# Twenty-five eigenvalue squarings copied back by ScalarE and VectorE in turn, the trace taken beside them

## The chip, the cores and the metric

The kernel runs on one core of one Trainium2 chip. The metric is the device time of one execution in microseconds (us); the median of several executions counts. A profiled execution of the kernel before is at hand, with a trace of every instruction. In names and rows PE is TensorE, PEld its weight loads, ACT ScalarE, DVE VectorE, POOL GpSimd and SP the engine that issues the large transfers.

## The reference

One layer on 128 graphs of 128 nodes with 256 features: a graph block, then a mixture of eight experts. Cut to what matters here:

```python
x = x + _L0_gnn_ref(_layernorm(x), adj, adj, ...)
x = x + _L0_ffn_ref(_layernorm(x), ...)

def _L0_gnn_ref(x, L, adjacency, ...):
    eig = jnp.linalg.eigvalsh(L)
    lam_max = eig[-1] + 1e-08
    L_norm = 2.0 * L / lam_max - jnp.eye(N)
    xp = jnp.einsum('mn,bnf->bmf', L_norm, x)
    h = relu(_layernorm(xp @ Wc + bc, g1, be1)); x1 = h + x
    ...  # attention of 4 heads over adjacency, layernorm, gelu MLP, layernorm
```

`L_norm` is one 128x128 matrix for all graphs, and nothing of the graph block can start before the largest eigenvalue is known.

## The kernel before

**The eigenvalue.** The kernel scales A + A^T into a matrix `sq`, squares it 25 times on PE, and reads the largest eigenvalue off the result. Each squaring is one product `s*s` in f32 from `sq[:, i % 2]` into a bank of `D2` (L1303, which PE runs as two instructions), and a copy of the bank back into `sq[:, (i + 1) % 2]` by DVE (L899), which the next product waits for (`eig_dve`). Every fourth squaring is divided by its trace so that f32 does not overflow: DVE takes the diagonal's sums (L893), PE adds them over the partitions with a product with ones (L1306), DVE takes the reciprocal (L896), and the copy back multiplies by it (L897). After the last squaring two sums (L903, L905), one more product with ones (L1310) and six small DVE operations give `LT`, the normalised matrix (L918, `lt_ready`).

**What else DVE does there.** Between the squarings DVE works off small jobs, at places given by three tuples of squaring numbers: the low halves of six weights (`split_lo`, L812, at squarings 4, 6, 8, 10, 12, 15), six bias rows in two f16 parts (`split_bias`, L836 to L841, at 14, 16, 18), and the statistics of the first group of graphs (`first_group`, L819 to L863, at 20 and 22). ACT makes the high halves of the weights (L619) as they land, then loads the table set for exp and ln, and takes the roots and the whitening of the first group (L746 to the end of its prologue).

**The pipeline.** Then the graph block runs over 32 groups of four graphs, as a software pipeline of one body (`tick`) for each engine: 10 ticks unrolled, 22 ticks in a loop of 11 rounds, 7 ticks to drain. The order of the work on each engine is written out by hand in `tick`; engines meet by semaphores. PE begins with `mix_graph` (L1340), which needs `LT`. After it the experts run over blocks of 256 rows (two passes).

Of the kernel before, what the change touches and what calls it, by code (L numbers as in the profile page):

```python
# [15 lines left out]
P = 128  # L16
# [3 lines left out]
NORM_EVERY = 4  # L20
# [57 lines left out]
def pipeline(eng, count, depth, tick, first, start=0, step=2, slot=None):  # L78
# [3 lines left out]
    for u in range(start, start + first):  # L82
        tick(Group(eng, u))
# [5 lines left out]
    for u in range(start + count, start + count + depth - 1):  # L89
        tick(Group(eng, u))  # L90
# [16 lines left out]
def build_program(nc, x, adj, Wc, bc, g1, be1, Wq, Wk, Wv, Wo, bo, g2, be2, W1, b1, W2, b2, g3, be3,  # L107
# [30 lines left out]
    with ctx:  # L138
# [146 lines left out]
        EIG_DVE = 3 + SQUARINGS + SQUARINGS // NORM_EVERY  # L285
# [11 lines left out]
        eig_act = sem("eig_act")  # L297
        lt_ready = sem("lt_ready")
# [226 lines left out]
        def _(pool):  # L525
# [64 lines left out]

            pool.wait_ge(w_loaded[1], 16 * 11)
            pipeline(pool, NG, 8, tick, 10)
# [21 lines left out]
        def _(act):  # L614
            act.wait_ge(eig_dve, 1)
            act.activation(sabs[:, :], S2[:, :], ACT.Abs, accum_out=tiny[:, 0:1]).then_inc(eig_act, 1)
            for n, (_, _, hi, _) in enumerate(JOBS):
                act.wait_ge(stage_loaded[n], 32 if n == 5 else 16)
                act.activation(hi, staged(n), ACT.Copy, scale=WS).then_inc(stage_hi, 1)  # L619
# [26 lines left out]
            def tick(u):  # L646
                m0, m1, m2, m3, m4, m5, m6, m7, m9 = (u.back(k) for k in (0, 1, 2, 3, 4, 5, 6, 7, 9))
                if m4.active(NG):
                    act.wait_ge(root_step[2], m4.n(0, 2, 1))
# [73 lines left out]
                if m5.active(NG):  # L723
                    act.wait_ge(f1_done[1], m5.n(1))
                    gelus(D2, 1).then_inc(hid_ready[1], 1)
                    load_tables(EXP_LN)
# [11 lines left out]
                if m0.active(NG):  # L738
                    act.wait_ge(stats_step[1], m0.n(0, 2, 2))
                    act.activation(lnv[:, 1], mv[:, 1, :, 1], ACT.Ln, bias=eps[:, 1:2]).then_inc(root_step[1], 1)  # L740
                    act.wait_ge(root_step[1], m0.n(0, 2, 1))
                    act.activation(root0[:, 1], lnv[:, 1], ACT.Exp, scale=-0.5).then_inc(root_step[1], 1)

            load_tables(EXP_LN)
            act.wait_ge(stats_step[0], 2)
            act.activation(lnv[:, 0], mv[:, 0, :, 1], ACT.Ln, bias=eps[:, 0:1]).then_inc(root_step[0], 1)  # L746
            act.wait_ge(root_step[0], 1)
            act.activation(root0[:, 0], lnv[:, 0], ACT.Exp, scale=-0.5).then_inc(root_step[0], 1)
            act.wait_ge(refine_step[0], 4)
            whiten(x0[:, 0], x_in[:, 0], shifts[:, 0], rstd[:, 0]).then_inc(x0_ready, 1)  # L750
            act.wait_ge(lt_ready, 1)
            pipeline(act, NG, 8, tick, 10)
# [35 lines left out]
        def _(dve):  # L788
# [8 lines left out]
            pe_n, jobs = [0], iter(range(len(JOBS)))  # L797
            SPLIT_AT, BIAS_AT, FIRST_AT = (4, 6, 8, 10, 12, 15), (14, 16, 18), (20, 22)
# [5 lines left out]
            def split_lo():  # L804

                n = next(jobs, None)
                if n is None:
                    return
# [22 lines left out]
            def split_bias(i, r):  # L831

                dve.wait_ge(w_loaded[1], 16 * 11)
                if i == BIAS_2:
# [4 lines left out]
                for c in range(2):  # L839
                    link(dve.tensor_scalar(bias_h[:, i, c * D:(c + 1) * D], rows[:, r], WS, None, ALU.mult))  # L840
                    dve.scalar_tensor_tensor(out=bias_h[HD:P, i, c * D:(c + 1) * D], in0=rows[HD:P, r], scalar=WS,  # L841
                                             in1=bias_h[HD:P, i, c * D:(c + 1) * D], op0=ALU.mult,
                                             op1=ALU.subtract).then_inc(bias_ready, 1)
# [38 lines left out]
            for i in range(SQUARINGS):  # L882
                if i in SPLIT_AT:
                    split_lo()
                elif i in BIAS_AT:
                    split_bias(BIAS_AT.index(i), (BO, B2, BC)[BIAS_AT.index(i)])
# [689 lines left out]
```

## Time and profile before

| | us |
|---|---|
| median of 3 runs (1886.35 to 1890.64) | 1889.01 |
| the profiled execution | 1889.58 |
| its span in the trace | 1887.7 |
| first squaring's product starts | 8.71 |
| last squaring's product starts | 48.17 |
| `LT` ends, `mix_graph` starts | 52.10, 52.15 |
| loop of the pipeline, one tick | 37.5 |
| PE, DVE, ACT, POOL busy | 1713.2, 1614.9, 1450.0, 817.8 |

Read it by stages: the first 52 us are the eigenvalue, up to about 330 the pipeline fills, to about 1160 it loops, to about 1365 it drains, and the rest is the experts. The shares of busy time over the whole span say nothing of the first stage.

### The profile page before, as it was taken

The numbers are of one execution on the slowest core, as the hardware profiler recorded it, in microseconds if no ns is written. First come the engines' busy times: TensorE is split into PE (matmuls) and PEld (weight loads), VectorE is DVE, ScalarE is ACT, GpSimd is POOL, SyncE is SP. The second block draws the span as 40 slices with busy tenths as digits, with TensorE's granted clock in tenths as the row PEclk, the third lists the DMA queues.
The fourth block names the chain that finished last, engine by engine and source line by source line (L and its number), as shares of the span: only waits on it lengthen the run. The fifth ranks groups of instructions, "written<-read, shape, count | busy, mean of one in ns | idle before, by whom it ended". The sixth has DMA issues, their size and how long they took to land.

```text
span 1887.7 us, 45766 instructions
## 1 busy us (share of the span) xinstructions
PE 1713.2 (91%) x13212; PEld 1314.0 (70%) x13213; DVE 1614.9 (86%) x4918; ACT 1450.0 (77%) x3532; POOL 817.8 (43%) x665
## 2 busy tenths in 40 slices
PE   5578999999999999999999999987089999899996
PEld 3466777777777777777777777664067787777775
DVE  4457799999999999999999999876668888788886
ACT  1267889988988898889888988866178898666664
POOL 0010214353334333443444344445546666666665
PEclk9889999999999999999999999998589999999998
DMA  5212234543444344444444443434555555577774
GB/s 130 48 40 59 59 69 110 127 102 92 112 119 103 95 115 113 103 102 112 110 105 105 109 109 89 92 89 115 143 143 176 173 171 162 154 225 229 231 232 120
DMA packets 349754, 231.00 MB, mean 122 GB/s; under 512 B 221291, under 2 KB 332909, under 8 KB 349552
## 3 DMA queue, kind: packets, MB, share of 16 engines
q1 hardware_dynamic: 323568, 162.54, 36.4%
q0 software_dynamic: 26112, 67.55, 10.2%
q8 instruction: 37, 0.61, 0.1%
q14 instruction: 37, 0.30, 0.1%
HBM read 99.49 MB, written 84.38 MB: 97 GB/s over the span
## 4 chain that ended last, share of the span: by engine, by line
PE 55%; DVE 27%; issue 8%; ACT 5%; DMA 2%; POOL 1%; DVEq 0%; SPq 0%; ACTq 0%; POOLq 0%
PE D L1543 10%; PE D L1349 10%; PE D L1525 10%; PE D L1359 9%; DVE st L819 6%; DVE oneh L937 3%; PE D L1511 3%; PE D L1387 3%; PE D L1402 3%; DVE shifts L1053 3%; PE D L1374 2%; DMA tT<-tr 2%; DVE xps L922 2%; DVE hb L1031 2%; DVE mv L825 1%
## 5 line engine op out<-in xcount | busy, mean ns | idle before, releaser
L560 POOL TENSOR_TENSOR prob<-prob,rinv 128x1024 f32<-128x1024 f32 x64 | 131.5, 2055 | 609.2 <-DVE rinv L1047 570.5
L566 POOL DMA_INDIRECT choice_rows<-row_out,slot_now x256 | 284.5, 1111 | 244.5 <-DVE row_out L1181 181.2
L1543 PE MATMUL D<-m_w,prob 128*128 x1728 | 222.4, 276 | 17.9 <-issue 13.5
L1349 PE MATMUL D<-w_f,hid 128*128 128x256 f32 x1024 | 228.6, 382 | 0.0
L1349 PEld LDWEIGHTS D<-w_f,hid 128*128 128x128 f32 x1024 | 196.5, 192 | 30.6 <-issue 0.6
L1543 PEld LDWEIGHTS D<-m_w,prob 128*128 128x128 f16 x1728 | 157.2, 98 | 78.0 <-issue 50.3
L601 POOL DMA_INDIRECT partial_sums<-x,idx x144 | 162.6, 1129 | 101.8 <-DVE x L1271 63.8
L623 ACT ACTIVATE prob<-prob,nmx 128x128 f32<-128x128 f32 x512 | 197.6, 393 | 4.8 <-DVE nmx L972 4.7
L601 POOL DMA_INDIRECT out_dram<-x,idx x144 | 160.0, 1111 | 89.9 <-DVE x L1271 49.3
L771 ACT ACTIVATE prob<-D,m_b 128x256 f16<-128x256 f32 x288 | 121.0, 471 | 92.1 <-PE D L1525 90.7
L1359 PE MATMUL D<-x2s,w_f 128*128 128x512 f16 x768 | 179.0, 384 | 4.4 <-DMA x2s<-x2r 4.4
L1359 PE MATMUL D<-x1s,w_qkv 128*128 128x512 f16 x768 | 170.9, 379 | 0.0
L1260 DVE SCALAR_TENSOR_TENSOR x<-D,m_b 128x512 f32<-128x512 f32 x144 | 99.5, 691 | 41.5 <-issue 39.6
L1359 PEld LDWEIGHTS D<-x2s,w_f 128*128 128x128 f16 x768 | 73.3, 98 | 87.7 <-DVE zb L994 5.1
L1359 PEld LDWEIGHTS D<-x1s,w_qkv 128*128 128x128 f16 x768 | 73.0, 97 | 83.3
L1250 DVE TENSOR_TENSOR prob<-hid,prob 128x512 f16<-128x512 f32 x144 | 100.1, 695 | 25.5 <-ACT hid L771 22.2
L771 ACT ACTIVATE hid<-D,m_b 128x256 f32<-128x256 f32 x288 | 121.2, 480 | 0.0
L1349 PE MATMUL D<-w_o,oT 128*128 128x256 f32 x512 | 115.7, 379 | 0.0
L1525 PE MATMUL D<-x2s,m_w 128*128 128x256 f16 x864 | 107.7, 274 | 5.5 <-DVE x2s L1244 5.5
L1525 PE MATMUL D<-x1s,m_w 128*128 128x256 f16 x864 | 108.3, 275 | 0.6 <-issue 0.5
L1349 PEld LDWEIGHTS D<-w_o,oT 128*128 128x128 f32 x512 | 97.3, 190 | 16.2
L1402 PE MATMUL D<-pT,v 128*64 128x128 f32 x1024 | 101.2, 279 | 3.3 <-ACT pT L718 2.4
(279 smaller groups left out, 4279.8 us busy)
## 6 DMA issues: line engine op xcount, KB each, us to landing
x_in<-in_x_dram SPq DMA_DIRECT2D x32, 512.0 KB, 5.2
x_res<-in_x_dram SPq DMA_DIRECT2D x32, 512.0 KB, 4.7
row_out<-choice_rows SPq DMA_DIRECT2D x36, 260.0 KB, 2.8
row_out<-choice_rows SPq DMA_DIRECT2D x36, 258.0 KB, 3.2
x<-choice_rows SPq DMA_DIRECT2D x18, 260.0 KB, 2.9
x<-choice_rows SPq DMA_DIRECT2D x18, 258.0 KB, 2.8
hb<-partial_sums SPq DMA_DIRECT2D x18, 256.0 KB
yb<-partial_sums SPq DMA_DIRECT2D x18, 256.0 KB
```

The lines of the kernel that those rows point to most:

```text
L560: return pool.tensor_tensor(prob[:, jj], prob[:, jj], rinv[:, jj].unsqueeze(2).to_broadcast([P, 8, P]), ALU.mult)
L566: pool.indirect_dma_start(out=slots[k], in_=row_out[:, g.par(), j, FROM[k]:FROM[k] + WIDTH[k]], in_offset=None, out_offset=bass.IndirectOf ...
L601: pool.indirect_dma_start(out=(partial, out_rows)[part], in_=y_out[b.off % NY][:, j, :], in_offset=None, out_offset=bass.IndirectOffsetOnA ...
L623: last = act.activation(prob[:, jj, i], prob[:, jj, i], ACT.Exp, bias=nmx[:, jj, i:i + 1], scale=float(1 / np.sqrt(HD)), accum_out=rsum[:, ...
L771: last = act.activation(dst[:, m, 0:BLK], D1[:, b.par() * 512 + m * BLK:b.par() * 512 + (m + 1) * BLK], ACT.Gelu, bias=m_b1[:, ds(e * KC + ...
L819: last = dve.bn_stats(st[:, k, j], src[:, j])
L1250: dve.tensor_tensor(hS[:, b.par(), 1], hid[:, 2 * b.par():2 * b.par() + 2, 0:BLK], hS[:, b.par(), 0], ALU.subtract).then_inc(mh_lo, 1)
L1349: last = pe.matmul(bank[:, j * D:(j + 1) * D], lhs[:, c, j * P:(j + 1) * P], w[:, c], start=False, stop=(j % 2 == 1 and c == chunks - 1))
L1359: last = pe.matmul(bank[:, m * GT:(m + 1) * GT], w[:, a, c, col + m * P:col + (m + 1) * P], parts[:, b, c], start=(n == 0), stop=(n == len ...
L1402: last = pe.matmul(bank[r * HD:(r + 1) * HD, col:col + P], v[:, g.par(), 2 * jj + j, h * HD:(h + 1) * HD], pT[:, r * 4 + j * 2 + m], start ...
L1525: last = pe.matmul(D1[:, b.par() * 512 + m * BLK:b.par() * 512 + (m + 1) * BLK], m_w[:, 0, a, ds(e * ES + c * D + m * P, P)], tS[b.par()][ ...
L1543: last = pe.matmul(D2[:, b.par() * 512 + j * D:b.par() * 512 + (j + 1) * D], hS[:, b.par(), p, c, j * P:(j + 1) * P], m_w[:, 1, a, ds(e * ...
```

## The change

The copies of the squarings alternate: the result of an even squaring is copied by DVE into `sq[:, 1]`, that of an odd one by ACT into `sq[:, 0]`. From squaring 2 on DVE takes the trace sums from the copied even result, PE multiplies them with ones behind the next odd squaring, and DVE multiplies the even result two squarings later by the square of the reciprocal. So there are eleven trace products instead of six. The small jobs of DVE move to `between(i)` behind each even squaring, in another order (the first group's statistics first); ACT's jobs move between its copies. The products with `be2` that give `f_b1` stand ahead of the last trace product. Apart from that, DVE and ACT lose waits in the pipeline: the tick is written out three times (fill, loop, drain), and 14 waits of DVE and 3 of ACT are left out of the loop's tick. All other instructions of the ticks keep their order.

```diff
-            for i in range(SQUARINGS):                       # DVE
-                if i in SPLIT_AT:
-                    split_lo()
...
-                pe_step()
-                src, dst = D2[:, (i % 2) * 512:(i % 2) * 512 + P], sq[:, (i + 1) % 2]
-                if i % NORM_EVERY == NORM_EVERY - 1:
...
+            for i in range(0, SQUARINGS, 2):
+                src, dst = D2[:, 0:P], sq[:, 1]
+                if i >= 4:
+                    dve.wait_ge(trace_done, i // 2 - 1)
                     link(dve.reciprocal(tiny[:, 6:7], D3[:, 256:257]))
+                    link(dve.tensor_tensor(tiny[:, 7:8], tiny[:, 6:7], tiny[:, 6:7], ALU.mult))
+                dve.wait_ge(squared, i + 1)
+                if i >= 4:
+                    dve.tensor_scalar(dst, src, tiny[:, 7:8], tiny[:, 7:8], ALU.mult, ALU.mult).then_inc(even_ready, 1)
                 else:
+                    dve.tensor_copy(dst, src).then_inc(even_ready, 1)
+                if 2 <= i < SQUARINGS - 1:
+                    dve.wait_ge(even_ready, i // 2 + 1)
+                    dve.tensor_tensor_reduce(sabs[:, :], dst, ident[:, :], 1.0, 0.0, ALU.mult, ALU.add,
+                                             tiny[:, 5:6]).then_inc(trace_part, 1)
+                between(i)
...
+            def between(i):
+                if i == 0:
+                    first_group(0)
+                elif i == 2:
+                    split_lo(0)
+                elif i == 4:
+                    first_group(1)
+                elif i <= 12:
+                    split_lo((i - 4) // 2)
+                elif i == 14:
+                    split_lo(5)
+                    split_bias(BIAS_O, BO, 0)
+                elif i == 16:
+                    split_bias(BIAS_O, BO, 1)
+                elif i == 18:
+                    split_bias(BIAS_2, B2, 0)
+                elif i == 20:
+                    split_bias(BIAS_2, B2, 1)
+                    split_bias(BIAS_C, BC, 0)
+                elif i == 22:
+                    split_bias(BIAS_C, BC, 1)
...
+            split_hi(0)                                      # ACT
             load_tables(EXP_LN)
+            HI_AFTER = {5: (1, 2), 7: (3,), 9: (4,), 11: (5,)}
+            for i in range(1, SQUARINGS, 2):
+                act.wait_ge(squared, i + 1)
+                act.activation(sq[:, 0], D2[:, 512:512 + P], ACT.Copy).then_inc(odd_ready, 1)
+                if i == 1:
+                    first_root()
+                for n in HI_AFTER.get(i, ()):
+                    split_hi(n)
+                if i == 13:
+                    first_whiten()
...
+                if i % 2:                                    # PE
+                    pe.wait_ge(even_ready, i // 2 + 1)
+                elif i:
+                    pe.wait_ge(odd_ready, i // 2)
+                pe.matmul(D2[:, (i % 2) * 512:(i % 2) * 512 + P], s, s, start=True, stop=True).then_inc(squared, 1)
+                if i % 2 and i >= 3:
+                    pe.wait_ge(trace_part, i // 2)
+                    pe.matmul(D3[:, 256:257], ones[:, :], tiny[:, 5:6], start=True, stop=True).then_inc(trace_done, 1)
...
                 if m2.active(NG):                            # DVE, the loop's tick, one of the 14 places
-                    dve.wait_ge(exp_done[0], m2.n(1))
                     dve.reciprocal(rinv[:, 0], rsum[:, 0]).then_inc(rinv_ready[0], 1)
```

PE's queue in the squarings, before: four squarings that each wait for DVE, then the trace product (`D<-tiny,ones`; `hb` holds `sq`).

```order
L1303 MATMUL D<-hb 128x128 [waits eig_dve] x4
L1306 MATMUL D<-tiny,ones 128x1 [waits eig_dve]
L1303 MATMUL D<-hb 128x128 [waits eig_dve] x4
L1306 MATMUL D<-tiny,ones 128x1 [waits eig_dve]
L1303 MATMUL D<-hb 128x128 [waits eig_dve] x4
```

The same place on PE after the change (`even_ready` comes from DVE, `odd_ready` from ACT, `trace_part` from DVE).

```order
L1849 MATMUL D<-hb 128x128 [waits odd_ready]
L1849 MATMUL D<-hb 128x128 [waits even_ready]
L1852 MATMUL D<-tiny,ones 128x1 [waits trace_part]
L1849 MATMUL D<-hb 128x128 [waits odd_ready]
L1849 MATMUL D<-hb 128x128 [waits even_ready]
L1852 MATMUL D<-tiny,ones 128x1 [waits trace_part]
```

A trace product now stands behind every odd squaring, ahead of the next even one in PE's queue, and the waits of the squarings themselves go to DVE and ACT in turn.

DVE's queue around a normalised squaring, before: the sums (L893), the reciprocal, the scaled copy, then one split of a weight and two plain copies.

```order
L893 ISA hb,tiny<-D,ident 128x128 [waits eig_pe]
L893 ISA tiny 128x1
L896 RECIPROCAL tiny<-D 128x1 [waits eig_pe]
L897 TENSOR_SCALAR hb<-D,tiny 128x128 [waits table_step]
L812 SCALAR_TENSOR_TENSOR w_qkv<-hid,w_qkv 128x512 [waits stage_hi]
L899 COPY hb<-D 128x128 [waits eig_pe] x2
```

The same part of DVE's queue after the change, one even squaring and the scaled copy of the next.

```order
L1016 TENSOR_SCALAR hb<-D,tiny 128x128 [waits squared,table_step]
L1022 ISA hb,tiny<-hb,ident 128x128 [waits even_ready]
L1022 ISA tiny 128x1
L916 SCALAR_TENSOR_TENSOR w_qkv<-hid,w_qkv 128x512 [waits stage_hi]
L1012 RECIPROCAL tiny<-D 128x1 [waits trace_done]
L1013 TENSOR_TENSOR tiny<-tiny 128x1 [waits table_step]
L1016 TENSOR_SCALAR hb<-D,tiny 128x128 [waits squared,table_step]
```

The scaled copy comes first, the sums and the small job after it, and the reciprocal of the trace stands ahead of the next even copy instead of between a product and its copy.

ACT's queue ahead of the pipeline, before (`lnv`, `root` and `x` belong to the first group).

```order
L619 ACTIVATE w_c<-hid 128x512 [waits stage_loaded0]
L619 ACTIVATE w_qkv<-hid 128x512 [waits stage_loaded1]
L619 ACTIVATE w_qkv<-hid 128x512 [waits stage_loaded2]
L619 ACTIVATE w_qkv<-hid 128x512 [waits stage_loaded3]
L619 ACTIVATE w_f<-zb 128x1024 [waits stage_loaded4]
L619 ACTIVATE w_rs<-w_r 128x16 [waits stage_loaded5]
L636 ACT_TABLE_LOAD
L746 ACTIVATE lnv<-mv,eps 128x4 [waits stats_step0]
L748 ACTIVATE root<-lnv 128x4 [waits root_step0]
L642 ACTIVATE x<-x_in,shifts,rstd 128x256 [waits refine_step0]
```

The same queue after the change, from its table load to the first group's whitening.

```order
L656 ACT_TABLE_LOAD
L853 ACTIVATE hb<-D 128x128 [waits squared]
L840 ACTIVATE lnv<-mv,eps 128x4 [waits stats_step0]
L842 ACTIVATE root<-lnv 128x4 [waits root_step0]
L853 ACTIVATE hb<-D 128x128 [waits squared] x2
L639 ACTIVATE w_qkv<-hid 128x512 [waits stage_loaded1]
L639 ACTIVATE w_qkv<-hid 128x512 [waits stage_loaded2]
L853 ACTIVATE hb<-D 128x128 [waits squared]
L639 ACTIVATE w_qkv<-hid 128x512 [waits stage_loaded3]
L853 ACTIVATE hb<-D 128x128 [waits squared]
L639 ACTIVATE w_f<-zb 128x1024 [waits stage_loaded4]
L853 ACTIVATE hb<-D 128x128 [waits squared]
```

Twelve copies (L853) now stand in ACT's queue, and the weight splits, the roots and the whitening stand behind one or another of them.

## Rows read from the trace of the kernel before

**Rows 1.** The page's first line.

```profile
span 1887.7 us, 45766 instructions
```

**Rows 2.** One stretch: us, then busy us (instructions) of PE, PEld, DVE, ACT, POOL; PEclk; DMA.

```profile
8.70:52.15 43.45, 24.63 (x88) 16.70 (x89) 22.97 (x88) 6.91 (x12) 0.00 (x0) 1.00 0.41 106
```

**Rows 3.** Chain that ended last, 8.7 to 52.15 us, shares by line.

```profile
by line: PE D L1303 37.3%; DVE hb L899 12.7%; PE D L1306 8.3%; issue 6.2%; DVE bias_h L841 5.8%; DVE hb L897 4.9%; DVE hb L893 4.0%; DVE bias_h L840 3.8%; DVE st L819 3.0%; DVE w_f L812 2.6%; DVE tiny L896 2.5%; PE D L1310 1.3%; DVE mv L825
```

**Rows 4.** Timeline: start us, us, engine, line, op, out<-in, count, [idle before <-releaser].

```profile
8.71 0.80 PE L1303 MATMUL D<-hb 128*128 128x128 f32 x2 [1.16 <-DVE hb L881]
9.54 0.29 DVE L899 COPY hb<-D 128x128 f32<-128x128 f32 x1 [0.89 <-PE D L1303]
...
9.89 0.80 PE L1303 MATMUL D<-hb 128*128 128x128 f32 x2 [0.38 <-DVE hb L899]
...
12.25 0.80 PE L1303 MATMUL D<-hb 128*128 128x128 f32 x2 [0.38 <-DVE hb L899]
...
13.44 0.59 PE L1306 MATMUL D<-tiny,ones 128*128 128x1 f32 x2 [0.39 <-DVE tiny L893]
...
14.27 0.35 DVE L897 TENSOR_SCALAR hb<-D,tiny 128x128 f32<-128x128 f32 x1
...
14.67 0.80 PE L1303 MATMUL D<-hb 128*128 128x128 f32 x2 [0.65 <-DVE hb L897]
```

**Rows 5.** Timeline, one pile of small jobs on DVE (some left out).

```profile
33.15 0.41 DVE L836 TENSOR_TENSOR rows<-rows 128x256 f32<-128x256 f32 x1
...
34.66 0.29 DVE L840 TENSOR_SCALAR bias_h<-rows 128x256 f16<-128x256 f32 x1
...
35.44 0.29 DVE L899 COPY hb<-D 128x128 f32<-128x128 f32 x1
```

**Rows 6.** Timeline, the last squaring and the end of the stage.

```profile
48.17 0.80 PE L1303 MATMUL D<-hb 128*128 128x128 f32 x2 [0.65 <-DVE hb L897]
...
51.76 0.34 DVE L918 SCALAR_TENSOR_TENSOR LT<-AT,tiny,ident 128x128 f32<-128x128 f32 x1
52.15 3.78 PE L1340 MATMUL D<-LT,x 128*128 128x128 f32 x16 [0.85 <-DVE LT L918]
```

**Rows 7.** Timeline, ACT operations near a 128x128 copy from PSUM, and one handover to PE.

```profile
5.44 0.31 ACT L616 ACTIVATE hb<-hb 128x128 f32<-128x128 f32 x1 [3.35 <-DVE hb L869]
...
88.64 1.02 ACT L665 ACTIVATE kT<-D 128x1024 f32<-128x1024 f32 x1 [1.57 <-PE D L1359]
...
89.71 2.06 PE L1387 MATMUL D<-kT,qT 64*128 64x128 f32 x32 [1.11 <-ACT kT L665]
...
95.05 0.39 ACT L623 ACTIVATE prob<-prob,nmx 128x128 f32<-128x128 f32 x1
...
108.25 0.59 ACT L717 ACTIVATE pT<-D 128x512 f32<-128x512 f32 x1
```

**Rows 8.** Timeline, the largest small jobs of the stage on DVE and ACT.

```profile
26.45 1.22 DVE L812 SCALAR_TENSOR_TENSOR w_f<-zb,w_f 128x1024 f16<-128x1024 f32 x1
...
41.13 1.39 DVE L819 BATCH_NORM_STATS2 st<-x_in 128x6 f32<-128x256 f32 x4
...
45.21 2.07 ACT L642 ACTIVATE x<-x_in,shifts,rstd 128x256 f32<-128x256 f32 x4 [1.70 <-DVE shifts L863]
```

**Rows 9.** DMA issues from 1 to 3 us: count, KB each, us to landing.

```profile
x_in<-in_x_dram SPq DMA_DIRECT2D x1, 512.0 KB, 4.3
```

**Rows 10.** Timeline, ACT's first splits of the attention weights, released by their transfer.

```profile
14.52 2.11 ACT L619 ACTIVATE w_qkv<-hid 128x512 f16<-128x512 f32 x3 [7.57 <-DMA hid<-in_L_gnn_Wq_dram]
```

**Rows 11.** Timeline, DVE in the loop of the pipeline.

```profile
705.77 0.69 DVE L993 TENSOR_TENSOR zb<-D,x 128x512 f32<-128x512 f32 x1 [0.58 <-PE D L1349]
...
713.38 0.16 DVE L1043 SCALAR_TENSOR_TENSOR rstd<-nt,root 128x4 f32<-128x4 f32 x1
713.46 0.20 DVE L1047 RECIPROCAL rinv<-rsum 128x8 f32<-128x8 f32 x1
```

**Rows 12.** Timeline, `mix_graph` in the loop.

```profile
715.24 1.95 PE L1340 MATMUL D<-LT,x 128*128 128x128 f32 x16
```

More of the change, by code:

```diff
@@ L75, in own_wait, with pipeline @@
         eng.wait_ge(semaphore, value)
-def pipeline(eng, count, depth, tick, first, start=0, step=2, slot=None):
+def pipeline(eng, count, depth, tick, first, fill=None, drain=None, start=0, step=2, slot=None):
     assert (start + first) % step == 0 and first >= depth - 1
@@ L82, in pipeline @@
     for u in range(start, start + first):
-        tick(Group(eng, u))
+        (fill or tick)(Group(eng, u))
     with eng.bass.Fori(start + first, start + count - 1, step, engines=[eng.engine],
@@ L589, in tick, with drain_tick @@
                     scatter(m6, 2)
+            def drain_tick(u):
+                m1, m5, m6, m7 = (u.back(k) for k in (1, 5, 6, 7))
+                if m1.active(NG):
+                    pool.wait_ge(rinv_ready[1], m1.n(1))
+                    normalise(1).then_inc(prob_ready[1], 1)
+                if m5.active(NG):
+                    pool.wait_ge(xres_loaded, m5.n(1, 16))
+                    pool.tensor_tensor(x_res[:, :, :], x_res[:, :, :], rows[:, BE3].unsqueeze(1).to_broadcast([P, T, D]), ALU.add).then_inc(xres_ready, 1)
+                if m7.active(NG):
+                    scatter(m7, 3)
+                if m6.active(NG):
+                    own_wait(pool, const_ready, (slot_ready, m6.n(1)))
+                    scatter(m6, 0)
+                    scatter(m6, 1)
+                    scatter(m6, 2)
             pool.wait_ge(w_loaded[1], 16 * 11)
-            pipeline(pool, NG, 8, tick, 10)
+            pipeline(pool, NG, 8, tick, 10, drain=drain_tick)
             def moe_tick(u, k):
@@ L795, in link @@
                 dve.wait_ge(table_step, chain[0])
-            pe_n, jobs = [0], iter(range(len(JOBS)))
-            SPLIT_AT, BIAS_AT, FIRST_AT = (4, 6, 8, 10, 12, 15), (14, 16, 18), (20, 22)
+            pe_n = [0]
             def pe_step():
@@ L802, in pe_step, with split_lo @@
                 dve.wait_ge(eig_pe, pe_n[0])
[L804 to L808, printed above, removed]
+            def split_lo(n):
                 _, _, hi, lo = JOBS[n]
@@ L838, in split_bias @@
                     dve.tensor_tensor(be2_h[:, 1], f_be2[:, :], be2_h[:, 0], ALU.subtract).then_inc(beta_ready, 1)
[L839 to L843, printed above, removed]
+                link(dve.tensor_scalar(bias_h[:, i, c * D:(c + 1) * D], rows[:, r], WS, None, ALU.mult))
+                dve.scalar_tensor_tensor(out=bias_h[HD:P, i, c * D:(c + 1) * D], in0=rows[HD:P, r], scalar=WS,
+                                         in1=bias_h[HD:P, i, c * D:(c + 1) * D], op0=ALU.mult,
+                                         op1=ALU.subtract).then_inc(bias_ready, 1)
             def first_group(part):
@@ L906, in _ @@
                                      tiny[:, 9:10]).then_inc(eig_dve, 1)
+            pe_step()
+            dve.scalar_tensor_tensor(out=f_b1[:, :], in0=D3[:, 512:512 + HC], scalar=1 / WS, in1=f_b1[:, :],
+                                     op0=ALU.mult, op1=ALU.add)
             pe_step()
@@ L1194, in _ @@
             dve.wait_ge(w_loaded[1], 16 * 11)
-            pipeline(dve, NG, 8, tick, 10, slot=0)
+            pipeline(dve, NG, 8, tick, 10, fill=fill_tick, drain=drain_tick, slot=0)
             dve.wait_ge(count_ready, NG)
```

569 lines of the change are left out of this document (522 added, 47 removed).

## The prediction

> **What bounds the kernel now.** The profiled execution took 1889.58 us: a span of 1887.7 us [rows 1] and 1.88 around it. It lies 0.57 above the median of the runs, 1889.01. I read by stages, beginning with the stretch that the change rewrites. From the first squaring's product at 8.71 to `mix_graph` at 52.15 PE is busy 24.6 of 43.5 us, DVE 23.0 and ACT 6.9 [rows 2]: no engine is full, so one chain sets the time. The chain of waits has the squarings' products at 37%, the plain copies at 13%, the trace products at 8%, and, as lines of their own, DVE's small jobs: the two bias lines alone are 9.6% [rows 3]. Everything after 52.15 waits for `LT` [rows 6], so what this chain loses the whole kernel loses, unless a later stage gives it back.
>
> The timeline gives the two steps of the chain. A plain squaring is product, copy by DVE, next product: 9.89 - 8.71 = 1.18 us, of which 0.80 is the product and 0.29 the copy; a result is picked up 0.03 after the product's end and 0.06 pass from the copy's end to PE [rows 4]. A normalised squaring takes 14.67 - 12.25 = 2.42: the sums end in a trace product at 13.44, the scaled copy starts at 14.27 [rows 4]. So each of the six normalisations costs 1.24 more. Twenty-four squarings lie between 8.71 and 48.17 [rows 4, 6], 39.46 us; 24 x 1.18 + 6 x 1.24 = 35.76, and the other 3.70 are copies that stand behind a small job in DVE's queue. The reader sees one such pile at 33.15: bias work up to 35.44, where the plain copy runs at last [rows 5].
>
> **The change, part by part.**
> Times are from e, the start of an even copy on DVE. The scaled copy takes 0.35 as before [rows 4] and PE starts the odd product at e + 0.40. That product ends 0.80 later, and ACT picks it up 0.03 after.
>
> *ACT's copy* of 128x128 from PSUM is not in the trace. From below: 512 columns take 0.59 and 1024 take 1.02 [rows 7], so 0.84 ns a column, and 128 columns would take 0.27. From above: an exp of 128 columns with its bias takes 0.39 [rows 7]. The nearest row is an Abs of 128x128 with 0.31 [rows 7], which I take. PE starts 0.05 after an ACT copy's end (88.64 + 1.02, then 89.71) [rows 7].
> The Trainium skill (ScalarE: Activation LUTs, "Rules for kernel authors") budgets about 0.3 us for each ACTIVATE with a bias pointer and about 0.83 ns an element; its slope agrees with 0.84 here, its fixed part does not with the plain copies, which leave 0.16. [...]
>
> So an odd step is 0.80 + 0.04 + 0.31 + 0.05 = 1.20 and a scaled even step 0.80 + 0.04 + 0.35 + 0.05 = 1.24; the first two even copies are plain, 1.18.
>
> *The trace* leaves the chain if three things fit. The sums run on DVE from e + 0.38 and are ready for PE by e + 0.75 (0.39 from a product's end to the trace product's start in rows 4), while the odd product runs to e + 1.20: PE does not wait for them. The trace product then stands between the odd and the even product in PE's queue; alone it takes 0.59 [rows 4], and PE is free there for 0.40, ACT's copy and its handovers. Its first weight load can run under the odd product's end, so I take nothing; the bound is 0.59 - 0.40 = 0.19 each, 2.1 for eleven. Last, its reciprocal and square take two small steps of DVE of about 0.20 each (a trace product's end at 14.03 to the scaled copy at 14.27 holds one) and must end by e + 2.44, the next even result. With the trace product done by e + 1.8 they end at e + 2.2: covered.
>
> *The small jobs* move behind the sums, from about e + 0.67, and have to end by e + 2.0, so 1.3 us of room. The splits of the weights fit, the longest with 1.22 [rows 8]. The first group's statistics (1.39 [rows 8], and five small steps after them, which have 0.70 left) stand at squaring 0, where there is no trace and 1.18 + 1.20 - 0.29 = 2.09 is free after the plain copy. Two do not fit: at 18 the sum of two rows and half a bias is 34.66 - 33.15 = 1.51, and at 20 two halves are 2 x 0.78 = 1.56 [rows 5]; they overrun by some 0.15 and 0.20. I count 0.35. ACT's own jobs stand behind its copies and have 2.44 - 0.31 = 2.13: the whitening, 2.07, just fits [rows 8], pairs of splits are 1.4 [rows 10]. Inputs are there in time: `x_in` lands at 1.28 + 4.3 = 5.6 [rows 9], and the attention weights at 14.5 and after [rows 10], where ACT asks for them behind squaring 5, near 16.
>
> *Sum.* From the first product to the 25th: 2 x 1.18 + 10 x 1.24 + 12 x 1.20 + 0.35 = 29.5, against 39.46. That is 10.0 less. The tail from 48.17 to 52.15 [rows 6] gains a scaled copy instead of a plain one (+0.06) and loses `f_b1`'s step ahead of `LT` (-0.08); the `be2` products run while DVE makes its last two sums. Together 10.0, and `mix_graph` starts near 42.1.
>
> *The waits left out of the ticks.* In the loop DVE's instructions follow each other without a gap where such a wait stood: the reciprocal at 713.46 waited for `exp_done[0]`, long reached, and starts 0.08 after the one before, while that one overlaps it [rows 11]. An already reached wait costs nothing there, so I take 0. From above: DVE waits 0.58 for PE once in a tick [rows 11], so more than that cannot be won in each of 22 ticks, and what is removed are a few register instructions; I allow 2 us for the lower end. From the other side: an instruction order that is unchanged leaves no new wait, so no loss.
>
> Then 1889.58 - 10.0 = 1879.6, and 1879.0 beside the median. I predict 1879.
>
> **The rivals.**
> *The squarings at full clock: 1873.* The page's clock reads 1.00 in the first stretch [rows 2], but the same 16 products of `mix_graph` take 3.78 at 52.15 [rows 6] and 1.95 in the loop [rows 12]: the first products run at 1.2 GHz, not 2.4, whatever the column says. A squaring's two instructions would be 2 x (3.78 - 1.95)/16 = 0.23 shorter at the higher level, 25 of them 5.7. For it: PE would be busy (2 x 0.80 + 0.59)/2.44 = 90% of a pair of squarings, against 0.80/1.18 = 68% before. Against it: the added work is short, and a gap of 0.4 before every product stays. The Trainium skill (TensorE: Matmul & The Clock Gate, "What's actually happening") has it that the default is the throttled clock and activity releases it; the trace agrees in direction only, since half of the products here never got it.
>
> *The trace product is not covered: 1881.* The 2.1 of the bound above. For it: two weight loads that are exposed when it runs alone. Against: the odd product hides one.
>
> *The fill gives some back: 1884.6.* The fill runs at changing clocks, and one group of `mix_graph` at the lower level costs 1.83 more [rows 6, 12]. Three groups that fall on the other side after the shift cost 5.5. For it: the fill's idle times move by 10 us. Against: they move together, since nothing there is released by a transfer that has not landed by then.
>
> *The trace stays on the chain: 1893, slower.* PE takes its queue in order. If `trace_part` came so late that the trace product began only when ACT's copy was done, each would cost what a normalisation costs now, 1.24; eleven are 13.6, the chain is 43.1, 3.7 longer than before. It turns into a loss at 10.0/11 = 0.91 a product. For it: eleven products instead of six, each ahead of a squaring in the queue. Against: the sums are ready 0.45 before the odd product ends, since DVE takes them ahead of its small jobs.
>
> *The waits do pay: 1877*, with the 2 us above. Rows 11 speak against it.
>
> **How the numbers follow.** Forecast, with 1876.5 to 1882 by ACT's copy at 0.27 or 0.39 (-0.5, +1.0) and the scatter of 2 us between runs: 60%. Full clock 12%, product not covered 11%, fill gives back 10%, trace on the chain 4%, waits pay 3%. A change under 0.2%, 3.8 us, cannot be told from none. Faster by more than that (below 1885.2): forecast, clock, product, waits, and a third of the fill's case, 89%. Within: the other two thirds, 7%. Slower: 4%. The range reaches from the full clock (1873) to the fill's case (1885).
>
> **What would show it.** Right: in the trace after, products 1.18 to 1.24 apart throughout, trace products between them without a wait of the next one, ACT copies near 0.31, the 25th product near 38.2, `mix_graph` near 42, and a tick of 37.5 as before. Wrong: an even product that waits for a trace product, copies of DVE behind small jobs at more than two squarings, squarings of less than 0.7, or a tick that is not the same length.

## The result, and the profile after

The changed kernel takes 1880.11 us (median of 6 runs, 1877.93 to 1881.74) against 1886.88 for the kernel before on the same chip: a ratio of 0.9963, 95% interval 0.9953 to 0.9973. That is 7.0 us (5.1 to 8.9) less. The forecast was 1879.0 with a range of 1873 to 1885, and 10.0 us of gain. The profiled execution after took 1880.25.

The stretch from the first squaring to `mix_graph` in the profile after: the answer's columns are those of [rows 2], and the line below it is the chain of waits there, as in [rows 3].

```profile
8.70:43.30 34.60, 23.47 (x98) 18.46 (x98) 24.31 (x102) 8.39 (x23) 0.00 (x0) 1.00 0.53 133
...
by line: PE D L1849 49.1%; DVE hb L1016 13.4%; issue 8.4%; ACT hb L853 8.3%; DVE bias_h L944 3.7%; DVE bias_h L943 2.1%; DVE hb L1018 1.7%; PE D L1865 1.7%; DVE hb L1022 1.7%; DVE LT L1043 1.0%; DVE tiny L1012 1.0%; DVE rows L940 1.0%; DVE 
```

The stretch is 8.85 us shorter, with the same 25 squarings and small jobs in it and five trace products more. The squarings' products (L1849) are now half of the chain, and the trace product, 8.3% before, no longer stands among the lines listed. ACT's copy (L853) is there, and the bias lines have fallen from 9.6% to 5.8%.

One pair of squarings and the end of the stage, from the timeline after (start us, us, engine, line; compare [rows 4] and [rows 6]):

```profile
12.22 0.80 PE L1849 MATMUL D<-hb 128*128 128x128 f32 x2 [0.38 <-DVE hb L1018]
...
12.81 0.43 PE L1852 MATMUL D<-tiny,ones 128*128 128x1 f32 x2
13.05 0.28 ACT L853 ACTIVATE hb<-D 128x128 f32<-128x128 f32 x1 [0.93 <-PE D L1849]
...
13.38 0.79 PE L1849 MATMUL D<-hb 128*128 128x128 f32 x2
...
14.29 0.41 DVE L1016 TENSOR_SCALAR hb<-D,tiny 128x128 f32<-128x128 f32 x1 [0.66 <-PE D L1849]
...
14.75 0.80 PE L1849 MATMUL D<-hb 128*128 128x128 f32 x2 [0.58 <-DVE hb L1016]
...
39.26 0.79 PE L1849 MATMUL D<-hb 128*128 128x128 f32 x2
...
43.30 3.79 PE L1884 MATMUL D<-LT,x 128*128 128x128 f32 x16 [1.42 <-DVE LT L1043]
...
50.43 4.96 PE L1918 MATMUL D<-w_c,xps 128*128 128x256 f16 x24
```

Read it from above. The odd product starts at 12.22, ACT copies it at 13.05, the even product starts at 13.38: an odd step of 1.16. The trace product ends at 13.24, before that copy is done at 13.33, so nothing waits for it. The scaled copy on DVE starts 0.12 after the even product's end (14.17) and lasts 0.41; the next odd product starts at 14.75, a scaled step of 1.37. The last product is at 39.26 and `mix_graph` at 43.30.

Behind it part of the lead goes, in these two traces. The first products with `w_c` take 4.96 us, where the kernel before has

```profile
59.27 3.76 PE L1374 MATMUL D<-w_c,xps 128*128 128x256 f16 x24
```

By the starts of `mix_graph`, the kernel after is ahead by 8.85 in the first group, 7.65 in the second, 8.59 in the sixth, and 8.14 in the last one, the 32nd. The loop's tick is the same: 37.45 us between two starts in it, 707.22 and 744.67, against 37.46 before. So 8.1 us reach the end of the loop, and that lies inside the interval of the timing. Whether the 0.7 between is the change's doing is taken up with the last experiments.

### The profile page after: what moved, and what is told of

Read it like the earlier page. It is cut to its first block, busy times and chain, and to the rows that moved or that the text cites. A ratio compares the mean times of both kernels' runs of the same rounds, so it can differ in the third digit from the quotient of the medians.

```text
span 1878.5 us, 45740 instructions
## 1 busy us (share of the span) xinstructions
PE 1713.2 (91%) x13222; PEld 1316.6 (70%) x13223; DVE 1613.5 (86%) x4932; ACT 1452.0 (77%) x3544; POOL 824.7 (44%) x665
## 4 chain that ended last, share of the span: by engine, by line
PE 57%; DVE 27%; issue 8%; ACT 5%; DMA 2%; POOL 1%; SPq 1%; DVEq 0%; ACTq 0%; POOLq 0%
PE D L1893 11%; PE D L2087 11%; PE D L2069 10%; PE D L1903 10%; DVE st L923 6%; DVE oneh L1062 3%; PE D L2055 3%; PE D L1931 3%; PE D L1946 3%; DVE shifts L1413 2%; PE D L1918 2%; DVE xps L1047 2%; DMA tT<-tr 1%; DVE hb L1392 1%; DVE mv L929 1%
## 5 line engine op out<-in xcount | busy, mean ns | idle before, releaser
L620 POOL DMA_INDIRECT out_dram<-x,idx x144 | 166.7, 1157 | 81.4 <-DVE x L1813 41.2
```

Of the source, the lines that this page charges most:

```text
L620: pool.indirect_dma_start(out=(partial, out_rows)[part], in_=y_out[b.off % NY][:, j, :], in_offset=None, out_offset=bass.IndirectOffsetOnA ...
```

## The experiments

All of them start from the changed kernel unless said otherwise. Where a run was timed several times, the ratio is to the kernel before on the same chip. For the squarings a single trace says enough: in four kernels that share the changed copies (the changed one, the one with the ticks of before, and two with dummy products, below) the 25th product starts at 39.25 to 39.27.

**Which half of the change pays.** The first kernel has the changed squarings and the ticks of before, with every wait; the second the squarings of before and the ticks of after.

```diff
 # the first: the waits of the ticks come back, for instance
+                    act.wait_ge(root_step[2], m4.n(0, 2, 1))
+                    act.wait_ge(f1_done[1], m5.n(1))
+                    act.wait_ge(d_ready, m7.n(1))
```

> The squarings as changed, the ticks of the pipeline with all their waits as before. Theory (the whole gain is made in the squarings and reached waits cost nothing): mix_graph starts at 43.3 +- 0.5 us as in the changed kernel, a loop tick is 37.46, and the time is within 1.5 us of the changed kernel's 1880.1, 6 to 7 us below the kernel before. Rival (the dropped waits pay): the tick is longer than in the changed kernel by 0.05 us or more and 2 us or more of the gain are missing.

> The squarings as before, the ticks without the dropped waits. Theory: mix_graph starts at 52.1, the loop tick is 37.45 to 37.46, time equal to the kernel before within 1.5 us. Rival (the dropped waits pay): 2 us or more below the kernel before, visible as a shorter tick or a shorter drain.

The squarings alone gave 1879.44 us, 0.9954 (0.9940 to 0.9968), with the 25th product at 39.25 and `mix_graph` at 43.29. The dropped waits alone gave 1887.7, 0.9996 (0.9986 to 1.0006), with `mix_graph` at 52.14 and a tick of 37.46. So all of the gain is made in the squarings, and the waits are worth nothing that can be measured. The interval of the ratio alone would leave room for 2.6 us; the tick, which is as long as before to 0.02 us, leaves none of that in the loop, where 2 us would be 0.09 in each of 22 ticks.

**Which half of the squarings' change pays.** One kernel keeps the trace beside the chain and lets DVE make all copies; the other copies in turn and puts the trace back on the chain, at every fourth squaring.

```diff
 # all copies on DVE
-                act.activation(sq[:, 0], D2[:, 512:512 + P], ACT.Copy).then_inc(odd_ready, 1)
+                    dve.tensor_copy(sq[:, 0], D2[:, 512:512 + P]).then_inc(odd_ready, 1)
 # trace in the chain
-                if i >= 4:
-                    dve.tensor_scalar(dst, src, tiny[:, 7:8], tiny[:, 7:8], ALU.mult, ALU.mult).then_inc(even_ready, 1)
+                if i % 4 == 2:
+                    dve.tensor_tensor_reduce(sabs[:, :], src, ident[:, :], 1.0, 0.0, ALU.mult, ALU.add,
+                                             tiny[:, 5:6]).then_inc(trace_part, 1)
...
+                    dve.tensor_scalar(dst, src, tiny[:, 6:7], None, ALU.mult).then_inc(even_ready, 1)
```

> The changed kernel, but the odd copies are DVE's too, right behind the sums and ahead of the small job; ACT keeps its other jobs. Read is the start of the 25th product, 39.26 in the changed kernel. Theory (ACT's share pays because it leaves DVE room for the small jobs, not because ACT copies faster: 0.28 against 0.29): each small job beyond some 0.6 now stands in front of the next even copy; 1.95 - 0.9, 1.22, 1.47 and 1.53 less 0.6 and small rests, 4 to 5.5 us in all, so 43.3 to 44.8. Rival (DVE has room enough for all copies): 39.3 to 39.8.

> Copies alternate as in the changed kernel, but the trace is taken and applied as before: at every fourth squaring (2, 6, ... 22, six times) DVE takes the sums from PSUM, waits for PE's product, and scales that same copy. Theory (the trace beside the chain is the other half of the gain): 12 odd steps of 1.16, 6 plain even ones of 1.17, 6 of 2.42 are 35.5 against 30.56, so the 25th product starts at 44.0 to 44.8. Rival (the small jobs that left the chain were the main part): 41.5 or less.

The 25th product of each, from their timelines, against 48.17 before [rows 6] and 39.26 after:

```profile
42.47 0.80 PE L1850 MATMUL D<-hb 128*128 128x128 f32 x2 [0.17 <-DVE hb L1024]
```

```profile
44.22 0.79 PE L1844 MATMUL D<-hb 128*128 128x128 f32 x2 [0.37 <-ACT hb L853]
```

With all copies on DVE it is at 42.47, so the trace beside the chain alone saves 5.70. That is earlier than the 43.3 to 44.8 of my theory: the even copies that stand behind an odd copy and small jobs in DVE's queue cost 3.5 us in all, with steps of 1.85, 2.23 and 2.28 at the worst instead of 1.37, and one of 2.12 at squaring 2, whose copy is plain, instead of 1.18. With the copies in turn alone it is at 44.22, so that alone saves 3.95. The steps there are 1.18, 1.16 and 2.42 throughout, with no other length: the 3.70 us of piled-up small jobs that the prediction counted in the kernel before are gone as soon as DVE has a copy to make only at every second squaring; the faster odd step is 12 x 0.02 = 0.24 of it. The new places of the jobs do not do this by themselves, as the kernel with all copies on DVE has them too and keeps its 3.5. The two savings add to 9.65 and together gave 8.91. What is missing is the 0.43 at squaring 12 and 0.12 at 20 and 22 (both below), and that the piles were 3.70 before but 3.5 with the trace beside the chain. A single execution of each took 1885.59 and 1884.05 us.

**How well the trace product is covered.** It is issued twice.

```diff
                     pe.matmul(D3[:, 256:257], ones[:, :], tiny[:, 5:6], start=True, stop=True).then_inc(trace_done, 1)
+                    pe.matmul(D3[:, 256:257], ones[:, :], tiny[:, 5:6], start=True, stop=True)
```

> The changed kernel with each of the eleven trace products issued twice on PE. Theory (the trace product is covered by ACT's copy with about 0.14 to spare): the second one, 0.43 long, shows for 0.2 to 0.3 each, so the 25th product starts 2.2 to 3.3 later, at 41.5 to 42.6. Rival (the product's two weight loads hide under other work whatever their number): less than 0.5 later. Rival (the product is already partly exposed): 0.43 each, 4.7 later, 44.

From its timeline, PE between an odd product and the even one behind it:

```profile
12.21 0.80 PE L1849 MATMUL D<-hb 128*128 128x128 f32 x2 [0.38 <-DVE hb L1018]
12.80 0.42 PE L1852 MATMUL D<-tiny,ones 128*128 128x1 f32 x2
13.09 0.57 PE L1853 MATMUL D<-tiny,ones 128*128 128x1 f32 x2
13.52 0.78 PE L1849 MATMUL D<-hb 128*128 128x128 f32 x2
```

The second one starts 0.29 after the first, and the even product comes at 13.52 instead of 13.38. The 25th is at 40.48, 1.22 later: 0.14 for each of eleven odd steps, of which the even steps, 1.35 instead of 1.37 to 1.45, return some 0.3. So one trace product has some 0.14 us to spare, and the second is half covered. My theory had priced it higher, at 2.2 to 3.3 in all, and both rivals fall too, under 0.5 and 4.7. A single execution took 1881.55 us.

**The scaled copy.** The step of 1.37 was 0.13 above the prediction's 1.24. The scaled copy of the change takes the square of the trace's reciprocal r twice, as two per-partition operands, so it multiplies by r to the fourth; here DVE makes r to the fourth beforehand and the copy takes that one operand.

```diff
                     link(dve.tensor_tensor(tiny[:, 7:8], tiny[:, 6:7], tiny[:, 6:7], ALU.mult))
+                    link(dve.tensor_tensor(tiny[:, 8:9], tiny[:, 7:8], tiny[:, 7:8], ALU.mult))
-                    dve.tensor_scalar(dst, src, tiny[:, 7:8], tiny[:, 7:8], ALU.mult, ALU.mult).then_inc(even_ready, 1)
+                    dve.tensor_scalar(dst, src, tiny[:, 8:9], None, ALU.mult).then_inc(even_ready, 1)
```

> The changed kernel, but the fourth power of the reciprocal is made by one more small DVE step beside the chain, and the scaled copy multiplies by one per-partition value instead of two. Theory (the second per-partition operand makes the scaled copy start late and run long: 0.12 from the product's end to its start and 0.41 of duration, where the plain copy has 0.03 and 0.29): the copy takes 0.35 and starts 0.03 to 0.07 after the product, eleven times 0.06 to 0.15, so the 25th product starts 0.7 to 1.6 us earlier than 39.26. Rival (the late start is that of any instruction with two waits, whatever its operands): only the duration falls, 0.06 each, 0.6 in all; and at the steps with large small jobs the extra step of 0.20 eats part of it.

```profile
13.38 0.79 PE L1850 MATMUL D<-hb 128*128 128x128 f32 x2
...
14.28 0.35 DVE L1017 TENSOR_SCALAR hb<-D,tiny 128x128 f32<-128x128 f32 x1 [0.46 <-PE D L1850]
...
14.69 0.80 PE L1850 MATMUL D<-hb 128*128 128x128 f32 x2 [0.52 <-DVE hb L1017]
```

The copy takes 0.35, as in [rows 4], and the step 1.31. The second operand costs the 0.06. The late start stays: 0.11 after the product's end, though the operand had been ready for 0.46. A plain copy starts 0.03 after it [rows 4]. In the kernel with the trace in the chain, where this copy follows DVE's own reciprocal and its product is long there, it starts 0.03 after the reciprocal. So the 0.08 is paid where a scaled copy waits for PE. The operand alone does not cost it, since behind the reciprocal the same copy has it too. That fits the rival, which put the late start down to two waits: this copy waits for `squared` and `table_step`, a plain one for PE alone. No run here gives a plain copy two waits, so the cause stays open. The time was 1877.01, 0.9945 (0.9929 to 0.9962), with the 25th product at 38.60. Of the 0.66 gained there, 0.42 is seven steps of 1.31 instead of 1.37, 0.49 a long step at squaring 12 that is gone (next), and 0.28 is lost at 20 and 22, where the extra small step stands behind the bias work (1.55 and 1.59 instead of 1.41 and 1.45).

**The long step at squaring 12.** The changed kernel takes 1.80 there instead of 1.37. Its chain of waits (start us, us) has at this place

```profile
24.37 0.48 issue
24.85 0.42 DVE hb L1016
```

where "issue" is time in which the engine waited for nothing that the profile shows. The kernels above that leave VectorE's program in the squarings as it is have the step too, 1.78 to 1.80. One kernel puts six one-column copies ahead of the squarings, where DVE waits for the first product; another seven (shown).

```diff
+            for c in (8, 9, 10, 12, 13, 14, 15):
+                dve.tensor_copy(tiny[:, c:c + 1], tiny[:, 3:4])
             for i in range(0, SQUARINGS, 2):
```

> As the changed kernel, with six one-column copies added on VectorE ahead of the squarings, in its wait for the first product (they cost no time on the chain if they fit in 0.88 us). They move every later VectorE instruction six places on in its program. Question: the step of 1.80 us at squaring 12 where its neighbours take 1.37. Theory (it hangs on a place in VectorE's program): the long step leaves squaring 12; it is found one scaled squaring earlier, at 10, if a scaled squaring takes six places in the program as it does in the listing, or nowhere on the chain if a wait takes a place of its own; 25th product at 39.26 or 38.83. Rival (it hangs on the time, the DMA traffic at 23 to 25 us): 1.80 at squaring 12 again.

> As the run before, with seven one-column copies. Theory (a place in VectorE's program): 1.37 at squaring 12; the long step is at squaring 10 if a scaled squaring takes seven places (its copy waits for two semaphores), else nowhere on the chain, and the 25th product is at 38.8 to 38.9. Rival (the time, the DMA traffic): 1.80 at squaring 12 again, 25th product at 39.26.

Scaled copies of squarings 10 and 12, first with six places (its line 1018), then with seven:

```profile
21.87 0.41 DVE L1018 TENSOR_SCALAR hb<-D,tiny 128x128 f32<-128x128 f32 x1 [0.66 <-PE D L1851]
...
24.41 0.41 DVE L1018 TENSOR_SCALAR hb<-D,tiny 128x128 f32<-128x128 f32 x1 [0.66 <-PE D L1851]
```

```profile
22.32 0.41 DVE L1018 TENSOR_SCALAR hb<-D,tiny 128x128 f32<-128x128 f32 x1 [1.08 <-PE D L1851]
...
24.85 0.41 DVE L1018 TENSOR_SCALAR hb<-D,tiny 128x128 f32<-128x128 f32 x1 [0.65 <-PE D L1851]
```

With six the long step is gone from the chain and the 25th product is at 38.82. With seven it has moved one scaled squaring earlier: 1.08 of idle time ahead of the copy of squaring 10, none too much at 12, and the 25th product is at 39.27. The copy starts 0.55 after its product's end there, in place of 0.12. So the stall belongs to a place in VectorE's program and not to the transfers at 23 to 25 us. The Trainium skill (Runtime: NRT & Kernel Launch, "Instruction fetch mechanics") has it that an engine's code is refilled in blocks, and that the cost of a boundary is mostly hidden. A stall that stays at a place in the program fits such a boundary, one that is not hidden here, but no run shows that it is one. The only transfer of instructions that the DMA view lists in the squarings starts between 27.5 and 28 in the changed kernel and between 22.9 and 23 with seven copies, behind the end of either stall (24.85 and 22.32), so it is not what the copy waited for. A single execution of each took 1881.49 and 1881.81 us.

**The clock in the squarings.** Two kernels add dummy f16 products, which no result uses, to the gaps between the squarings: the first two behind each even product, the second (which also has the two edits of the last experiment below) three behind each even and one behind each odd product. The first also has five behind the last trace product.

```diff
+                if i % 2 == 0:
+                    spin(2)
 # and in the second kernel, in place of it
+                spin(D1, 1 if i % 2 else 3)
```

> The changed kernel with idle work on PE: two f16 products of 256 columns into an unused bank after each even squaring, in the 0.58 us that PE waits for DVE's copy, and five after the last trace product. Theory (the squarings run at the lower clock because PE is not busy enough, and the clock can be raised): part of the squarings takes 0.55 to 0.60 instead of 0.80, each 0.23 less, up to 5 us in all, and mix_graph takes about 2 us instead of 3.8. Rival (the idle work does not raise the clock there): the squarings stay at 0.80, the chain is the same or up to 0.1 us longer for each even squaring (1.2 us), and the time is equal to the changed kernel's or 1 us above it.

> As the kernel with one pointer and busy fill, with dummy products in the squarings too: three behind each even product (in the 0.72 us before the next squaring can begin) and one behind each odd product and its trace product. Theory (TensorE's clock stays at its lower level in the squarings): squarings stay at 0.79 to 0.80 us, 25th product at 38.5 to 39.5 (later by what the dummies hold up), the time 1870 to 1873.5. Rival of the prediction (squarings at the higher clock): squaring products of 0.40 to 0.45, 25th product at 28 to 32, the time 1860 to 1865.

With two, the squarings keep 0.79 to 0.80 us and the 25th product its place, 39.27; the time is 1880.84, 0.9959 (0.9944 to 0.9974). The theory falls and the rival holds. With dummies in every gap:

```profile
21.38 0.85 PE L1846 MATMUL D<-spread_h,ones_h 128*128 128x256 f16 x3
22.11 0.51 PE L1854 MATMUL D<-hb 128*128 128x128 f32 x2
...
26.31 0.49 PE L1854 MATMUL D<-hb 128*128 128x128 f32 x2 [0.65 <-DVE hb L1017]
...
28.36 0.49 PE L1854 MATMUL D<-hb 128*128 128x128 f32 x2 [0.39 <-DVE hb L1017]
...
29.22 0.80 PE L1854 MATMUL D<-hb 128*128 128x128 f32 x2
```

Stretches of the same kernel (columns as in [rows 2]):

```profile
8.70:22.10 13.40, 13.25 (x53) 9.33 (x53) 9.38 (x43) 4.38 (x11) 0.00 (x0) 1.00 0.83 196
22.10:29.20 7.10, 5.84 (x36) 4.02 (x35) 6.50 (x27) 3.17 (x9) 0.00 (x0) 0.99 1.00 277
29.20:38.00 8.80, 8.54 (x35) 6.09 (x35) 7.27 (x33) 0.83 (x3) 0.00 (x0) 0.50 0.01 4
```

My theory for this run falls, and its rival too. A product goes from 0.80 to 0.51 and 0.49 at 22.11, after PE had been busy 13.25 of 13.40 us with the dummies, and back to 0.80 at 29.22, after two gaps of 0.65 and 0.39 in which PE waited for DVE. Between, a step takes 0.85 to 1.00 where DVE keeps up, and small jobs on DVE set it where it doesn't (1.47 behind the split of `w_f`, 1.20 behind bias work). The 25th product is at 37.15, 1.47 earlier than without these dummies, and far from the 28 to 32 that a higher clock throughout would give. The Trainium skill (TensorE: Matmul & The Clock Gate, "What's actually happening") has the throttled clock as the default that activity releases; this run agrees, with 0.80 before and 0.49 after. And the column PEclk is to be read with care: it says 1.00 in the first of these stretches, whose products take 0.80, and 0.50 in the third, whose products take 0.80 too. A single execution took 1872.79 us.

**What the fill takes back.** Dummies again, in the first half-passes of the pipeline only, where PE waits for other engines; then the same together with the copy that takes one operand.

```diff
             last.then_inc(eig_pe, 1)
+            spin(D1, 2)
...
             pe.matmul(D3[:, 256:258], ones[:, :], tiny[:, 8:10], start=True, stop=True).then_inc(eig_pe, 1)
+            spin(D1, 6)
...
+                    if u.reg is None and u.off < 2:
+                        spin(D1, 8)
...
+                    if u.reg is None and u.off == 0:
+                        spin(D1, 40)
...
+            SPIN_AT = {2: 30, 3: 8, 4: 8}
```

> The changed kernel with idle work on PE at the fill's gaps: f16 products of 256 columns into unused banks, 2 and 6 around the last trace product, 8 behind the first two mix_graph, 40 behind the first group's last product, 30, 8 and 8 ahead of mix_graph of groups 2 to 4. Theory (part of the squarings' gain is given back in the fill because the clock is low there, the first w_c products took 4.96 in the changed kernel against 3.76 in the kernel before and 2.78 at the higher clock): mix_graph of the first groups takes 1.95 to 2.1 instead of 3.8 and w_c 2.8, and the time falls by 3 to 7 us against the changed kernel, to 1873 to 1877. Rival (the clock of the fill is beside the path): within 1.5 us of 1880.

> Two edits together: the scaled copy takes one per-partition number (r to the fourth, made beforehand) instead of two, and TensorE multiplies dummy tiles in the gaps of the first two half-passes. Theory (two separate savings, the copy's in the squarings and the clock's in the fill): 25th squaring product at 38.5 to 38.7, first groups of products of the fill at the higher clock as in the kernel with the dummies alone (w_c products 2.78 us), and 0.6 to 2.4 us below that kernel's 1873.2, so 1870.5 to 1872.7. Rival (in the fill another chain, ACT's whitening and the DMAs, is last once TensorE is fast, so an earlier squaring end is not passed on): within 0.4 us of 1873.2, with the second mix_graph still at 62.2 to 62.5.

From the timeline with the fill's dummies alone:

```profile
43.32 3.78 PE L1890 MATMUL D<-LT,x 128*128 128x128 f32 x16
...
50.05 2.78 PE L1924 MATMUL D<-w_c,xps 128*128 128x256 f16 x24
```

The first `w_c` products take 2.78 in place of 4.96, and the lead over the kernel before grows from 8.83 at the first `mix_graph` to 13.21 at the sixth; it is 12.50 at the last one, where the changed kernel has 8.14. The time is 1873.17, 0.9928 (0.9914 to 0.9942), as the theory had it. One part of the theory missed: the `mix_graph` of the first two groups stays at 3.78, and what is saved lies behind them. So the dummies bring the changed kernel some 4.4 us by the trace (12.50 - 8.14) and 6.6 by the two ratios (0.35% of 1887; an estimate from their two intervals is 3 to 10). The kernel before was not run with them. Its own first `w_c` products take 3.76 against 2.78, so it may gain by them too, and the 4.4 are not what the change lost.

In the fill the lead of the changed kernel falls by 0.7, from 8.85 to 8.14, and that this is the change's doing is not shown. The kernel with the dropped waits alone has the squarings of before and starts `mix_graph` at 52.14, but its first `w_c` products are

```profile
58.87 4.45 PE L1881 MATMUL D<-w_c,xps 128*128 128x256 f16 x24
```

Its lead over the kernel before is -0.42 in the third group, +0.74 in the fourth and +0.59 in the last one. So the end of the loop moves by about as much where the squarings are unchanged, and the same products run at another mix of the two levels. Over the ten kernels without dummies in the fill, the lead changes between the first and the last `mix_graph` by -1.18 to +0.58.

With the one-operand copy as well as the fill's dummies the time is 1873.22, 0.9919 (0.9905 to 0.9932). The second `mix_graph` then starts at 61.68 instead of 62.40, and the lead at the last one is 13.68, so the earlier end of the squarings is passed on, as the theory had it. The time is that of the rival, within 0.4 of 1873.2, and not the theory's 1870.5 to 1872.7; that it became shorter the two intervals do not show. By its ratio, either kernel beats both the kernel before and the changed one.

## Why the prediction was right, and where it missed

The direction and the place are right: the gain is in the squarings, and nowhere else. The step that was mis-sized is the scaled even step. Point by point:

- *Odd step, 1.20.* It is 1.16. ACT's copy, which no row of before showed, takes 0.28; I took 0.31 from an Abs of the same size, and the slope of the larger copies [rows 7] would have given 0.27. Twelve steps are 0.48 shorter than predicted. The budget of the Trainium skill (ScalarE: Activation LUTs, "Rules for kernel authors") is for an ACTIVATE with a bias pointer, and this copy has none, so neither 0.28 nor the 0.16 that the prediction set against it speaks against it. For an exp of 128 columns with its bias the budget gives an estimated 0.41, and the trace, with 0.39 [rows 7], agrees.
- *Scaled even step, 1.24.* It is 1.37, ten times, so 1.3 us more. I had said "The scaled copy takes 0.35 as before", but the copy of the change has two per-partition operands and takes 0.41, and it starts 0.12 after the product instead of 0.03 to 0.04. Of the 0.13, the longer copy is 0.06 and the later start the rest. The diff showed the second operand; no row of before showed such a copy waiting for PE.
- *The trace product, 0 with a bound of 0.19 each.* It is covered with 0.14 to spare, as the run with two of them shows. The rival with 1881 is refuted.
- *Small jobs, 0.35.* The jobs placed at 18 and 20 hold up the next scaled copy, as reckoned, but by 0.04 and 0.08 beyond the step of 1.37, not by 0.15 and 0.20. The longer step gives DVE more room, so this miss hangs on the one above.
- *A stall of 0.43 at squaring 12* was not in the sum. Two runs put it at a place in VectorE's program.
- *The chain, 29.5.* It is 30.56. The terms above make up the difference: 1.3 - 0.48 - 0.23 + 0.43 = 1.02 of 1.06. The tail from the 25th product to `mix_graph` is 4.04, where the prediction's terms give 3.96.
- *The waits, 0.* Right: 0.9996 alone, with an unchanged tick. The rival with 1877 is refuted by the tick; the interval of that ratio would not rule it out.
- *The fill gives some back* was a rival with 10%. In the two profiled executions 8.85 becomes 8.14, and products at the lower clock are seen, as the rival had it: 1.2 us more in the first `w_c` products (4.96 against 3.76). But its size, 5.5, was far off, and the 0.7 is no more than the fill varies by with the squarings of before, so that the shift caused it is not shown.
- *The squarings at full clock* was a rival with 12%. It is refuted for the changed kernel, whose products take 0.79 to 0.80 throughout. The prediction says that half of the products "here" never got the higher clock; of the squarings of the kernel before, none did, as all 25 take 0.80. That it could be had with more on PE, one run shows for a part of the stage, and there a squaring's product is 0.31 shorter (0.80 to 0.49), not 0.23.
- *The trace stays on the chain, slower*, is refuted by the same rows that show the cover.

So 10.0 expected became 8.9 at `mix_graph` by the mis-sized copy and the stall, 8.1 at the end of the loop, where the fill's own scatter is as large as the difference, and 7.0 in the medians, whose interval (5.1 to 8.9) holds the 8.1. That 1879.0 came within 1.1 us of the measured 1880.11 is in part luck: the gain was 3.0 smaller than forecast, and the kernel before came out 2.1 us below the 1889.01 from which the forecast was reckoned.

## What to carry to other kernels

Where a chain runs through one engine that also has small jobs, count what the jobs cost the chain: here the second copying engine was worth 3.95 us with the trace in the chain and 3.21 (42.47 - 39.26) with it beside, nearly all because it ended the queueing and only 0.24 because its step is faster. An operation that the change writes in a new form, with one more operand or a new thing to wait for, is a new operation: price it from a row of that form or keep the range open for it. After a latency chain has been shortened, look at the clock of the stage behind it: here dummy products in its gaps were worth 4.4 us by the trace, and the one-operand copy in the chain 0.7.

## What the runs showed that was not expected

- A DVE copy from PSUM of 128x128 takes 0.29 plain, 0.35 with one per-partition operand and 0.41 with two; a scaled one that waits for PE starts 0.11 to 0.12 after the product's end, a plain one 0.03, and whether the operand or the second wait makes the difference was not told apart.
- A place in VectorE's program can cost 0.43 us when it comes to lie on the chain; moving the program by six places hid it, by seven moved it to the scaled squaring before.
- The granted clock in the profile's rows read 1.00 in a stretch whose products ran at the lower of the two levels, so the level is better read from the duration of a product that also occurs elsewhere.
- Products that no result needs, put in TensorE's gaps of the fill, took some 4.4 us off the changed kernel by the trace and 6.6 by the medians.
- With the squarings of before and `mix_graph` at the same time, the first `w_c` products took 3.76 us in one kernel and 4.45 in the other: the level of the clock in the fill is not fixed by the order of the work alone.
